# Graph layer with a segment sum over sorted edges: loop boundary at step 25, tall loads from step 48, tall ids turned in four rounds

## The chip, the cores and the metric

One core of a Trainium2 chip (trn2) runs the whole kernel in one launch. The metric is device time in microseconds (us), the median of three runs. The profile is of one further execution of the same program.

## What is computed

There are 6,250 nodes with 128 features, and 200,000 edges with 128 features each; `dst` gives the node an edge belongs to and is sorted. All is float32.

```python
agg = segment_sum(edge_attr, dst, 6250)               # 200000x128 -> 6250x128
h = relu(concat([x, agg, u[0] for every node]) @ W1 + b1)
y = h @ W2 + b2
out = layernorm(x + y)                                # per node, eps 1e-5
```

`dst` is drawn as 6250 * r^2 with r uniform, then sorted, so the low nodes have many edges each and the high nodes few. The edge features are 102.4 MB, almost all that has to be read.

## The kernel before

**Steps.** The edges, but for the first 320, are cut into 65 steps of 3,072. Step 0 takes the last 3,072 edges (the sparse end), step 64 the first (the dense end). Five steps make a lap; there are 13 laps. Each step has one load of 1,536 KB into one of five slots (`slots`, SLOTS = 5).

**Three load layouts** (`load`, L328 to L334). All three fill a slot in the same shape, 24 edges for each of 128 partitions; they differ in how many neighbouring edges a partition takes in a row. Up to step 29 it takes six (L334: four pieces of 3,072 bytes), from step 30 (DENSE) twelve (L332: two pieces of 6,144 bytes), from step 50 (TALL) all 24 (L330: one piece of 12,288 bytes). A layout is usable only where so long a run of sorted edges spans under 32 nodes; `judge` (L694) tests that in lap 8, and if the test fails `general` computes everything again another way.

**One step.** VectorE (DVE) builds two matrices of zeros and ones: `hot` (L615) from the local node numbers, in `edge_node`, and `row_hot` (L631), three steps ahead (AHEAD = 3). TensorE (PE) makes 96 products with 32 columns each, `level1` (L860), from `hot` and the slot into `rows_ps`; ScalarE (ACT) copies that to `rows` (L444); TensorE makes `level2` (L872) from `rows` and `row_hot` into `cols_ps`; VectorE adds that to `agg_t` (`add`, L641). `level1` of step t waits for the load (edges_in), for `hot` and for the copy of an earlier step. The load of step t, on SyncE's queue (SP), waits for `level1` of step t - 5 (L353), and in this order all 65 loads are issued; the stores of the result stand behind them on the same queue (L356 to L359).

**Two loops.** `sparse_lap` runs laps 0 to DENSE_LAP - 1, `dense_lap` the rest; TensorE and VectorE have each loop as real code with a lap register, ACT, POOL and SP are written out. In a sparse lap `level2` of a step comes after `level1` of the next, and row_hot, `level2` and `add` are 224 columns wide (COLS); in a dense lap `level2` comes in its own step and they are 128 wide (DENSE_COLS). Each lap also finishes one block of 512 nodes from the lap before: products L880, L886, L895, L904 on TensorE, residual, variance and normalise on VectorE (L653, L663 to L672, L678), the bias and the reciprocal deviation on GpSimd (POOL, L399, L408).

**Local node numbers.** At the start `dst_local` (L583) holds each run's node numbers less the run's lowest. TensorE turns them (L1004 for the six-edge steps, L1023 for the twelve-edge ones) and ACT and DVE copy them home into `edge_node` (L500, L595, L436). Those of the steps from TALL on are turned by VectorE itself: `turn_tall_ids` (L681) makes four transposes of 32 partitions (L687) into `tall_ids`, waits for them (`then`), makes two copies into `edge_node` (L691) and waits again. It stands in `sparse_lap` behind an If, at step 2 of lap 3 (TURN = 3):

```python
if j == 2:
    residual(lap - 1, lap - 1)
    with dve.If(lap == TURN):
        turn_tall_ids()
...
make_hot(t + AHEAD, j + AHEAD, None if mixed else False)
```

Steps whose first three hots are built ahead of a lap's end choose their width by an If (`mixed`, `make_row_hot`, L622 to L628).

**Semaphores.** A load counts 16 on its slot's semaphore as it lands, and `level1` waits for all 16.

Of the kernel before, what the change touches and what calls it, by code (L numbers as in the profile page):

```python
# [21 lines left out]
SPAN = 32  # L22
TILES = P // SPAN
# [12 lines left out]
LAP = 5  # L36
# [1 line left out]
HOTS = LAP  # L38
AHEAD = 3
SETS = (0, 1, 0, 1, 2)  # L40
DENSE_LAP = 6
DENSE = DENSE_LAP * LAP
TALL = 10 * LAP

TURN = 3

JUDGE = 8

GROUPS = 2
# [8 lines left out]
def residual_gnn_layer(nc, x, dst, edge_attr, u, w1, b1, w2, b2, out):  # L58
# [3 lines left out]
    steps = edges // STEP  # L62
# [8 lines left out]
    laps = steps // LAP  # L71
    width = max(nodes + COLS, chunks * BLOCK)
    assert feats == P and GROUPS * (steps - 1) == P and TURNS == RUN // 2 and 0 < rest_more and 0 < rest_even
    assert steps == laps * LAP and DENSE_LAP + 1 < laps - 2
    assert blocks == laps - 1 and 0 < last_even < last <= P and BLOCK - FIRST == P * (ROWS - 1)


# [10 lines left out]

    tall_steps = held - TALL
    tall_parts = GROUPS * tall_steps  # L90
# [21 lines left out]
    with ctx:  # L112
        def sb(name, shape, dt=F32):
            return ctx.enter_context(nc.sbuf_tensor(name, shape, dt))
# [4 lines left out]
        def sem(name):  # L119
            return ctx.enter_context(nc.semaphore(name))  # L120
# [7 lines left out]
        part = sb("part", [P, 1])  # L128
# [32 lines left out]
        tall_ids = sb("tall_ids", [P, RUNS, SPAN])  # L161
# [75 lines left out]
        ids_turned = sem("ids_turned")  # L237
        ids_copied = sem("ids_copied")
        wide_ids_copied = sem("wide_ids_copied")
        rows_turned = sem("rows_turned")  # L240
        row_node_made = sem("row_node_made")
        bases_made = sem("bases_made")
# [47 lines left out]
        def ids_home(k, s0, s1):  # L290

            return edge_node[:, s0:(s1 if s1 >= 0 else None):-1, k::SHARE, :].rearrange("p s g r -> p r s g")

        def tall_ids_home(part):
            return edge_node[part, held - 1:TALL - 1:-1, :, :].rearrange("p s c r -> p (c r) s")

# [5 lines left out]
        def by_steps(ids):  # L302
            return ids.rearrange("p r (s g) -> p r s g", g=GROUPS)
# [23 lines left out]
        def _(sp):  # L327
            def load(t):  # L328
                if t >= TALL:
                    sp.dma_start(slots[:, t % SLOTS, :, :].rearrange("p c x -> p (c x)"), edge_tall[steps - 1 - t]).then_inc(edges_in[t % SLOTS], 16)  # L330
                elif t >= DENSE:
                    sp.dma_start(slots[:, t % SLOTS, :, :].rearrange("p (b c) x -> p b (c x)", b=GROUPS), edge_wide[steps - 1 - t]).then_inc(edges_in[t % SLOTS], 16)  # L332
                else:
                    sp.dma_start(slots[:, t % SLOTS, :, :], edge_steps[steps - 1 - t]).then_inc(edges_in[t % SLOTS], 16)  # L334
# [92 lines left out]
        def _(act):  # L427
# [6 lines left out]
            def copy_wide_ids(k):  # L434
                act.wait_ge(ids_turned, SHARE + k + 1)
                A.activation(ids_home(k, TALL - 1, DENSE - 1), by_steps(wide_ids_ps[k][:, :, tall_parts:]), ACT.Copy).then_inc(wide_ids_copied, 1)  # L436

# [71 lines left out]
            for lap in range(laps):  # L509
                dense_lap = lap >= DENSE_LAP  # L510
                for j in range(LAP):
# [25 lines left out]
        def _(dve):  # L537
            V = nc.vector
            count = [0]

            def then(ins):
                count[0] += 1
                ins.then_inc(prep, 1)
                dve.wait_ge(prep, count[0])
# [36 lines left out]
            for c in range(SHARE):  # L581
                of = slice(HALVES * c, HALVES * (c + 1))
# [14 lines left out]
            def make_rows():  # L597

                dve.wait_ge(base_spread, 1)
                V.tensor_copy(base_col[:, :], base_col_ps)  # L600
                then(V.tensor_copy(base_all[:, :], base_all_ps))
                dve.wait_ge(rows_turned, 1)
                V.tensor_copy(row_node[:, held, :], span_row[:, :].broadcast_to([P, HALVES]))
                V.tensor_tensor(row_node[:, held - 1::-1, :].rearrange("p s h -> p h s"), row_ps,
                                base_all[:, :].unsqueeze(1).broadcast_to([P, HALVES, held]), ALU.subtract).then_inc(row_node_made, 1)
                dve.wait_ge(row_node_made, 1)

            def make_hot(t, j, dense_step):
                i = j % HOTS
                known = isinstance(t, int)  # L610
                if not (known and t < HOTS):

                    dve.wait_ge(level1_done, t - HOTS + 1)
                    dve.wait_ge(level2_done, t - HOTS + 1)
                V.tensor_tensor(hot[i][:, :, :],  # L615
                                edge_node[:, bass.ds(t, 1), :, :].rearrange("p o c r -> p (o c r)").unsqueeze(2).broadcast_to([P, RUNS, SPAN]),
                                iota[:, 0:SPAN].unsqueeze(1).broadcast_to([P, RUNS, SPAN]), ALU.is_equal).then_inc(hot_made, 1)
                if known and t == 0:
                    make_rows()
                make_row_hot(t, i, dense_step)  # L620

            def make_row_hot(t, i, dense_step):  # L622
                if dense_step is None:

                    with dve.If(t < DENSE):
                        make_row_hot(t, i, False)
                    with dve.If(t > DENSE - 1):
                        make_row_hot(t, i, True)  # L628
                else:
                    n = DENSE_COLS if dense_step else COLS  # L630
                    V.tensor_tensor(row_hot[i][:, :, 0:n],  # L631
                                    row_node[:, bass.ds(t, 1), :].rearrange("p o h -> p (o h)").unsqueeze(2).broadcast_to([P, HALVES, n]),
                                    iota[:, 0:n].unsqueeze(1).broadcast_to([P, HALVES, n]), ALU.is_equal).then_inc(row_hot_made, 1)
# [9 lines left out]
            def step_bases(t, n):  # L643
                return nc.values_load_multi_w_load_instructions(
                    bases[0:1, bass.ds(t, n)], engines=[dve.engine], min_val=0, max_val=nodes - 1,
                    skip_runtime_bounds_check_because="the vector engine keeps them in these bounds")[1]
# [31 lines left out]
                    done = V.tensor_scalar(row(i, r), row(i, r), moments[:, r, 0:1], rstd[:, r:r + 1], ALU.subtract, ALU.mult)  # L678
                done.then_inc(normed, 1)

            def turn_tall_ids():  # L681


                of = dst_local[0:SPAN, :, :].rearrange("s w e -> s (w e)").rearrange("s (p r) -> s r p", r=RUNS)
                for k in range(TILES):
                    b = k % GROUPS
                    done = V.transpose(tall_ids[k * SPAN:(k + 1) * SPAN, :, :], of[:, :, b * SPAN:(b + 1) * SPAN])  # L687
                then(done)
                for g in range(GROUPS):
                    part = slice(g * HALF, (g + 1) * HALF)  # L690
                    done = V.tensor_copy(tall_ids_home(part), tall_ids[part, :, g:tall_parts:GROUPS])  # L691
                then(done)

            def judge():  # L694

# [25 lines left out]
            def counts(lap):  # L721

                for j in range(-1, LAP + AHEAD + 1):
                    dve.compute_val(lap * LAP + j)
                for n in range(2):
                    dve.compute_val(lap + n)
                return step_bases(lap * LAP, LAP)

            def sparse_lap(lap):
                at = counts(lap)  # L730
                for j in range(LAP):
                    t = lap * LAP + j

                    mixed = not isinstance(lap, int) and j + AHEAD >= LAP
                    add(t, at[j], False)
                    if not isinstance(lap, int):
                        if j == 2:
                            residual(lap - 1, lap - 1)
                            with dve.If(lap == TURN):
                                turn_tall_ids()  # L740
                        elif j == 3:
                            variance(lap - 1, lap - 1)
                        elif j == 4:
                            normalise(lap - 1, lap - 1)
                    make_hot(t + AHEAD, j + AHEAD, None if mixed else False)

            def dense_lap(lap):
                at = counts(lap)
# [32 lines left out]
            dve.wait_ge(rest_done, 1)  # L781
            V.tensor_tensor(agg_t[:, 0:SPAN], agg_t[:, 0:SPAN], hid_ps[:, 0:SPAN], ALU.add).then_inc(added, 1)
            sparse_lap(0)
            with dve.Fori(1, DENSE_LAP) as lap:
                sparse_lap(lap)

            dve.wait_ge(first_in, 16)
            V.tensor_copy(edge_node[:, held, :, :].rearrange("p c r -> p (c r)"), first_int[:, :])
            with dve.Fori(DENSE_LAP, laps) as lap:
                dense_lap(lap)  # L790
# [48 lines left out]
        def _(pe):  # L839
# [181 lines left out]
            for k in range(SHARE):  # L1021
                for r in range(RUN):
                    done = T.transpose(wide_ids_ps[k][:, r, :], of[:, k * RUN + r::WIDE], ident[0:wide_parts, 0:wide_parts])  # L1023
                done.then_inc(ids_turned, 1)
            with pe.Fori(0, DENSE_LAP) as lap:
                sparse_lap(lap)
# [65 lines left out]
```

## Time and profile before

| | us |
|---|---|
| median of 3 runs | 275.88 (275.78 to 275.94) |
| the profiled execution's own time | 276.12 |
| its span, first to last instruction | 274.4 |
| PE busy | 213.2 (78%) |
| DVE busy | 177.2 (65%) |
| ACT busy | 50.8 (19%) |
| POOL busy | 41.5 (15%) |
| queue q1 (SP's loads and stores), share of 16 DMA engines | 95.9% |
| mean granted TensorE clock | 0.938 |

The mean rate of the DMA engines over the span is 401 GB/s. Busy shares are averages over stages; which engine or queue sets the end is read from the stages. Times in the rows below are us from the start of the span; L860 is line 860 of the kernel.

### The profile page before, as it was taken

The numbers are of one execution on the slowest core, as the hardware profiler recorded it, in microseconds if no ns is written. First come the engines' busy times: TensorE is split into PE (matmuls) and PEld (weight loads), VectorE is DVE, ScalarE is ACT, GpSimd is POOL, SyncE is SP. The second block draws the span as 40 slices with busy tenths as digits, with TensorE's granted clock in tenths as the row PEclk, the third lists the DMA queues.
The fourth block names the chain that finished last, engine by engine and source line by source line (L and its number), as shares of the span: only waits on it lengthen the run. The fifth ranks groups of instructions, "written<-read, shape, count | busy, mean of one in ns | idle before, by whom it ended". The sixth has DMA issues, their size and how long they took to land.

```text
span 274.4 us, 15313 instructions
## 1 busy us (share of the span) xinstructions
PE 213.2 (78%) x6767; PEld 168.7 (61%) x6767; DVE 177.2 (65%) x435; ACT 50.8 (19%) x100; POOL 41.5 (15%) x49
## 2 busy tenths in 40 slices
PE   0874899987886449999884789895898897867872
PEld 0763687855655347877653658674766676655751
DVE  7842285793674997596874436959928769465542
ACT  0410122311211201122210211322022212121210
POOL 6400020030210012040300200300303003030020
PEclk9998699999999859999999599999599999999997
DMA  7999999999999999999999999999999999999994
GB/s 252 391 396 401 400 401 404 402 401 405 402 406 402 401 402 402 404 401 415 416 418 409 416 412 414 421 415 416 418 426 428 422 425 432 418 430 422 429 393 174
DMA packets 28863, 110.06 MB, mean 401 GB/s; under 512 B 2008, under 2 KB 3374, under 8 KB 26926
## 3 DMA queue, kind: packets, MB, share of 16 engines
q1 hardware_dynamic: 25588, 105.83, 95.9%
q10 hardware_dynamic: 3258, 4.00, 4.0%
q8 instruction: 10, 0.16, 0.2%
q14 instruction: 7, 0.06, 0.1%
HBM read 106.63 MB, written 3.20 MB: 400 GB/s over the span
## 4 chain that ended last, share of the span: by engine, by line
PE 58%; issue 13%; DVE 12%; DMA 12%; POOL 1%; ACT 1%; DVEq 1%; POOLq 0%; ACTq 0%
PE rows_ps L860 31%; PE cols_ps L872 14%; DMA slots<-in_edge_attr 12%; PE hid_ps L904 4%; PE hid_ps L886 3%; DVE tall_ids L687 3%; PE hid_ps L895 3%; PE hid_ps L880 2%; ACT rows L444 1%; DVE hot L615 1%; DVE z L678 1%; DVE first_of_pair L570 1%; POOL rstd L408 1%; DVE dst_local L583 1%; DVE high L696 1%
## 5 line engine op out<-in xcount | busy, mean ns | idle before, releaser
L860 PE MATMUL rows_ps<-slots,hot 64*32 64x128 f32 x6240 | 113.4, 285 | 35.7 <-issue 23.4
L860 PEld LDWEIGHTS rows_ps<-slots,hot 64*32 64x32 f32 x6240 | 93.6, 110 | 53.5 <-issue 50.7
L641 DVE TENSOR_TENSOR agg_t<-agg_t,cols_ps 128x128 f32 (+1 forms) x65 | 21.5, 331 | 84.1 <-PE cols_ps L872 83.8
L872 PE MATMUL cols_ps<-row_hot,rows 128*128 128x128 f32 (+1 forms) x260 | 56.3, 341 | 11.4 <-ACT rows L444 6.3
L615 DVE TENSOR_TENSOR hot<-edge_node,iota 128x768 f32<-128x768 f32 x65 | 61.8, 952 | 2.5 <-issue 1.6
L444 ACT ACTIVATE rows<-rows_ps 128x256 f32<-128x256 f32 x65 | 25.0, 384 | 177.3 <-PE rows_ps L860 170.1
L872 PEld LDWEIGHTS cols_ps<-row_hot,rows 128*128 128x128 f32 x260 | 40.8, 198 | 25.3 <-ACT rows L444 13.1
L408 POOL TENSOR_TENSOR rstd<-var_eps,minus_half 128x4 f32<-128x4 f32 (+1 forms) x13 | 16.6, 1275 | 196.7 <-DVE var_eps L672 196.7
L631 DVE TENSOR_TENSOR row_hot<-row_node,iota 128x256 f32<-128x256 f32 (+1 forms) x65 | 38.4, 591 | 0.0
L399 POOL TENSOR_TENSOR z<-x_rows,b_all 128x512 f32<-128x512 f32 (+1 forms) x13 | 17.2, 1323 | 29.8 <-PE hid_ps L880 29.8
L678 DVE TENSOR_SCALAR z<-z,moments,rstd (+1 forms) x49 | 17.2, 410 | 1.1 <-POOL rstd L408 1.0
L464 ACT ACTIVATE x_t<-hid_ps 128x512 f32<-128x512 f32 (+2 forms) x13 | 13.2, 1017 | 8.4 <-PE hid_ps L880 8.4
L904 PE MATMUL hid_ps<-w_sb,hid 128*128 128x128 f32 x98 | 13.9, 283 | 0.5 <-ACT hid L475 0.5
L886 PE MATMUL hid_ps<-x_t,w1x 128*128 128x512 f32 (+1 forms) x26 | 13.4, 596 | 0.5 <-DVE agg_t L641 0.5
L904 PEld LDWEIGHTS hid_ps<-w_sb,hid 128*128 128x128 f32 x98 | 12.3, 191 | 2.0 <-issue 1.4
L475 ACT ACTIVATE hid<-hid_ps,bias 128x512 f32<-128x512 f32 (+2 forms) x13 | 8.5, 654 | 21.9 <-PE hid_ps L895 20.3
L895 PE MATMUL hid_ps<-agg_t,w1a 128*128 (+1 forms) x24 | 11.8, 574 | 0.5 <-DVE agg_t L641 0.5
L663 DVE BATCH_NORM_STATS2 stats<-z 128x6 f32 (+1 forms) x49 | 10.7, 279 | 0.0
L653 DVE TENSOR_TENSOR z<-z,hid_ps 128x512 f32 (+1 forms) x13 | 8.5, 653 | 1.6 <-PE hid_ps L904 1.6
L880 PE MATMUL hid_ps<-ident,x_rows 128*128 128x128 f32 x49 | 8.2, 289 | 0.8 <-issue 0.2
L687 DVE STREAM_TRANSPOSE tall_ids<-dst_local 32x768 f32<-32x768 f32 x4 | 8.3, 2072 | 0.0
L895 PEld LDWEIGHTS hid_ps<-agg_t,w1a 128*128 128x128 f32 x24 | 4.4, 189 | 5.5 <-issue 4.7
(119 smaller groups left out, 70.3 us busy)
## 6 DMA issues: line engine op xcount, KB each, us to landing
slots<-in_edge_attr SPq DMA_DIRECT2D x65, 1536.0 KB, 14.9
x_rows<-in_x ACTq DMA_DIRECT2D x11, 256.0 KB
out<-z SPq DMA_DIRECT2D x11, 256.0 KB
dst_int<-in_dst SPq DMA_DIRECT2D x1, 384.0 KB, 3.9
dst_int<-in_dst ACTq DMA_DIRECT2D x1, 384.0 KB, 4.6
x_rows<-in_x ACTq DMA_DIRECT2D x1, 192.0 KB
out<-z SPq DMA_DIRECT2D x1, 192.0 KB
rest_slot<-in_edge_attr ACTq DMA_DIRECT2D x1, 128.0 KB, 8.5
```

The source lines that it names most:

```text
L399: G.tensor_tensor(z[:, bass.ds(i, 1), 0:m, :].rearrange("p o r f -> p (o r) f"), x_rows[:, 0:m, :], b2_all[:, :].unsqueeze(1).broadcast_to ...
L408: G.tensor_tensor(rstd[:, 0:m], var_eps[:, 0:m], minus_half[:, 0:m], ALU.pow).then_inc(rstd_made, 1)
L444: A.activation(rows[i][:, :, :], rows_ps[i][:, :, 0:feats], ACT.Copy).then_inc(rows_copied, 1)
L615: V.tensor_tensor(hot[i][:, :, :], edge_node[:, bass.ds(t, 1), :, :].rearrange("p o c r -> p (o c r)").unsqueeze(2).broadcast_to([P, RUNS, ...
L631: V.tensor_tensor(row_hot[i][:, :, 0:n], row_node[:, bass.ds(t, 1), :].rearrange("p o h -> p (o h)").unsqueeze(2).broadcast_to([P, HALVES, ...
L641: V.tensor_tensor(cols, cols, cols_ps[:, 0:n], ALU.add).then_inc(added, 1)
L678: done = V.tensor_scalar(row(i, r), row(i, r), moments[:, r, 0:1], rstd[:, r:r + 1], ALU.subtract, ALU.mult)
L860: done = T.matmul(rows_ps[i][c * SPAN:(c + 1) * SPAN, h, 0:feats], hot[j][part, c * RUN + r, :], slots[part, j, c, r * feats:(r + 1) * fea ...
L872: done = T.matmul(cols_ps[:, 0:n], rows[i][:, h, :], row_hot[j][:, h, 0:n], start=(h == 0), stop=(h == HALVES - 1))
L886: T.matmul(hid_ps[:, 0:n], w1x[:, :], x_t[:, 0:n], start=True, stop=False)
L895: done = T.matmul(hid_ps[:, 0:n], w1a[:, :], agg_t[:, bass.ds(at, n)], start=False, stop=True)
L904: done = T.matmul(y_ps[:, r, :], hid[:, r * P:(r + 1) * P], w2_sb[:, :], start=True, stop=True)
```

## The change

DENSE_LAP goes from 6 to 5, so step 25 is the first with twelve edges in a row and lap 5 becomes the first dense lap; the first step with 24 in a row becomes 48 instead of 50. `turn_tall_ids` becomes one transpose for each call, and four Ifs in `sparse_lap` call it in laps 1, 2, 3 and 4, each time behind the make_hot of step 0, 1, 3 or 4 of the lap. The two copies home, with a wait ahead and one behind, stand between the two loops (`bring_tall_ids`). The shapes that follow from DENSE and TALL change with them: the six-edge ids copied home are those of 25 steps (300 elements a partition, not 360), the twelve-edge ones 23 steps (276, not 240), the tall ones 16 steps (384, not 336).

```diff
-DENSE_LAP = 6
+DENSE_LAP = 5
 DENSE = DENSE_LAP * LAP
-TALL = 10 * LAP
-
-TURN = 3
+TALL = 48
+
+TURN = 1
...
-            def turn_tall_ids():
+            def turn_tall_ids(k):
                 of = dst_local[0:SPAN, :, :].rearrange("s w e -> s (w e)").rearrange("s (p r) -> s r p", r=RUNS)
-                for k in range(TILES):
-                    b = k % GROUPS
-                    done = V.transpose(tall_ids[k * SPAN:(k + 1) * SPAN, :, :], of[:, :, b * SPAN:(b + 1) * SPAN])
-                then(done)
+                b = k % GROUPS
+                V.transpose(tall_ids[k * SPAN:(k + 1) * SPAN, :, :], of[:, :, b * SPAN:(b + 1) * SPAN]).then_inc(tall_turned, 1)
+
+            def bring_tall_ids():
+                dve.wait_ge(tall_turned, TILES)
                 for g in range(GROUPS):
                     part = slice(g * HALF, (g + 1) * HALF)
-                    done = V.tensor_copy(tall_ids_home(part), tall_ids[part, :, g:tall_parts:GROUPS])
-                then(done)
+                    V.tensor_copy(tall_ids_home(part), tall_ids[part, :, g:tall_parts:GROUPS]).then_inc(tall_home, 1)
+                dve.wait_ge(tall_home, GROUPS)
...
+            turned_at = {0: 0, 1: 1, 3: 2, 4: 3}
+
             def sparse_lap(lap):
...
                         if j == 2:
                             residual(lap - 1, lap - 1)
-                            with dve.If(lap == TURN):
-                                turn_tall_ids()
...
                     make_hot(t + AHEAD, j + AHEAD, None if mixed else False)
+                    if not isinstance(lap, int) and j in turned_at:
+                        with dve.If(lap == TURN + turned_at[j]):
+                            turn_tall_ids(turned_at[j])
...
             with dve.Fori(1, DENSE_LAP) as lap:
                 sparse_lap(lap)
+            bring_tall_ids()
```

## Rows read from the trace of the kernel before

**Rows 1.** The page: busy shares, rate in 40 slices, the load queue.
```profile
PE 213.2 (78%) x6767; PEld 168.7 (61%) x6767; DVE 177.2 (65%) x435; ACT 50.8 (19%) x100; POOL 41.5 (15%) x49
...
GB/s 252 391 396 401 400 401 404 402 401 405 402 406 402 401 402 402 404 401 415 416 418 409 416 412 414 421 415 416 418 426 428 422 425 432 418 430 422 429 393 174
...
q1 hardware_dynamic: 25588, 105.83, 95.9%
```
**Rows 2.** The page: the chain that ended last, by engine and by line.
```profile
PE 58%; issue 13%; DVE 12%; DMA 12%; POOL 1%; ACT 1%; DVEq 1%; POOLq 0%; ACTq 0%
PE rows_ps L860 31%; PE cols_ps L872 14%; DMA slots<-in_edge_attr 12%; PE hid_ps L904 4%; PE hid_ps L886 3%; DVE tall_ids L687 3%; PE hid_ps L895 3%; PE hid_ps L880 2%; ACT rows L444 1%; DVE hot L615 1%; DVE z L678 1%; DVE first_of_pair L570 1%; POOL rstd L408 1%; DVE dst_local L583 1%; DVE high L696 1%
```
**Rows 3.** Stretches: busy by engine, then clock, DMA share, GB/s.
```profile
42.00:122.00 80.00, 64.16 (x2065) 50.82 (x2064) 57.17 (x118) 14.51 (x27) 12.09 (x8) 0.94 1.03 403
134.00:200.00 66.00, 51.29 (x1647) 39.88 (x1646) 43.99 (x118) 11.40 (x23) 9.97 (x8) 0.90 1.02 416
208.00:262.00 54.00, 43.52 (x1576) 34.97 (x1582) 35.55 (x96) 10.97 (x23) 7.54 (x6) 1.00 1.01 425
...
186.00:196.00 10.00, 5.63 (x204) 4.48 (x203) 9.32 (x33) 1.84 (x3) 2.33 (x2) 0.84 1.02 420
...
243.00:250.00 7.00, 4.95 (x204) 4.12 (x204) 5.31 (x18) 1.57 (x4) 2.29 (x2) 1.00 1.00 425
...
88.00:99.00 11.00, 2.97 (x104) 2.52 (x104) 10.50 (x9) 1.45 (x2) 0.00 (x0) 0.77 1.03 402
...
67.00:80.00 13.00, 9.30 (x310) 7.33 (x309) 9.45 (x25) 2.23 (x5) 3.01 (x2) 1.00 1.03 402
```
**Rows 4.** Starts of level1: chain in laps 2 and 3, timeline in lap 11.
```profile
72.84 1.58 PE rows_ps L860 x95
...
76.73 1.58 PE rows_ps L860 x95
...
243.08 1.58 PE L860 MATMUL rows_ps<-slots,hot 64*32 64x128 f32 x96 [0.94 <-issue]
246.77 1.58 PE L860 MATMUL rows_ps<-slots,hot 64*32 64x128 f32 x96 [0.80 <-DMA slots<-in_edge_attr]
```
**Rows 5.** The page: issues of the loads, size and time to landing.
```profile
slots<-in_edge_attr SPq DMA_DIRECT2D x65, 1536.0 KB, 14.9
```
**Rows 6.** Timeline of lap 3: the turn, and what waited for it.
```profile
88.76 8.33 DVE L687 STREAM_TRANSPOSE tall_ids<-dst_local 32x768 f32<-32x768 f32 x4
...
99.72 1.67 PE L860 MATMUL rows_ps<-slots,hot 64*32 64x128 f32 x49 [7.67 <-DVE hot L615]
```
**Rows 7.** Groups of instructions, VectorE's part of a sparse step.
```profile
L615 DVE TENSOR_TENSOR hot<-edge_node,iota 128x768 f32<-128x768 f32 x65 | 61.8, 952 | 2.5 <-issue 1.6 <-DVE edge_node L691 0.4 <-ACT edge_node L500 0.2
...
L631 DVE TENSOR_TENSOR row_hot<-row_node,iota 128x448 f32<-128x448 f32 x30 | 19.6, 653 | 0.0
...
L641 DVE TENSOR_TENSOR agg_t<-agg_t,cols_ps 128x224 f32 x30 | 11.6, 386 | 38.3 <-PE cols_ps L872 38.1
```
**Rows 8.** Groups of instructions that bring ids home.
```profile
L436 ACT ACTIVATE edge_node<-rows_ps 128x240 f32<-128x240 f32 x2 | 1.3, 654 | 2.1 <-PE rows_ps L1023 2.0
L691 DVE COPY edge_node<-tall_ids 64x336 f32<-64x336 f32 x2 | 1.0, 483 | 0.0
...
L500 ACT ACTIVATE edge_node<-rows_ps 128x360 f32<-128x360 f32 x1 | 0.9, 882 | 0.0
```
**Rows 9.** Two loads in a row, then the instruction queue at 177 to 179 us.
```profile
L332 SPq DMA_DIRECT2D slots<-in_edge_attr x1: 368/368/368, 166.3 to 166.3; - x1
DMA to landing us min/median/max: 9.5/9.5/9.5
...
L332 SPq DMA_DIRECT2D slots<-in_edge_attr x1: 367/367/367, 169.4 to 169.4; - x1
DMA to landing us min/median/max: 11.9/11.9/11.9
...
q8 instruction: 1, 0.02, 3.5%
```

More of the change, by code:

```diff
@@ L73, in residual_gnn_layer @@
     assert feats == P and GROUPS * (steps - 1) == P and TURNS == RUN // 2 and 0 < rest_more and 0 < rest_even
-    assert steps == laps * LAP and DENSE_LAP + 1 < laps - 2
+    assert DENSE_LAP == TURN + TILES and steps == laps * LAP and DENSE_LAP + 1 < laps - 2
     assert blocks == laps - 1 and 0 < last_even < last <= P and BLOCK - FIRST == P * (ROWS - 1)
@@ L239, in residual_gnn_layer @@
         wide_ids_copied = sem("wide_ids_copied")
+        tall_turned = sem("tall_turned")
+        tall_home = sem("tall_home")
         rows_turned = sem("rows_turned")
```

## The prediction

> **What bounds the kernel now.** I read the page's busy shares first. TensorE at 78% and VectorE at 65% leave room, while the queue of loads and stores has 95.9% of all 16 DMA engines, at a rate that hardly moves from slice to slice except in two steps, near slices 19 and 30 [rows 1]. The chain of waits says something else: 58% TensorE, 12% VectorE, the four transposes of the tall ids among them with 3% [rows 2]. Which of the two is the bound decides the forecast, so I went to the stretches. While VectorE turns the tall ids, from 88 to 99 us, TensorE is busy for 2.97 of 11 us, and yet the DMA engines move 402 GB/s, as in the quiet stretch of 67 to 80 us [rows 3]. The loads run some 15 us ahead [rows 5], so the stall eats into landed or queued slots and the engines that move bytes never notice. A chain goes through an engine's wait even where the time is given back later; the rate shows that it is.
>
> Two more readings say that loads set the pace. In quiet laps `level1` starts 3.89 us apart in the six-edge part (72.84, 76.73) and 3.69 apart in the 24-edge part (243.08, 246.77), though its own work is 1.58 us, and one of these starts is released by the load itself [rows 4]. And 1,536 KB, which is 1.573 MB, at 402 GB/s take 3.91 us, at 425 GB/s 3.70 us [rows 3, 5]: the same spacing. So the time is the sum of the loads' transfer times, then a tail from the last `level1` to the last store, which the change doesn't touch.
>
> **The loads, the one term on the path.** The rate differs by layout: over the whole six-, twelve- and 24-edge parts 403, 416 and 425 GB/s, in quiet stretches 402, 420 and 425 [rows 3]. One load then takes, in the whole parts, 3.903, 3.781 and 3.701 us, and in the quiet stretches 3.913, 3.745 and 3.701 us. The whole parts hold the loads of x and of instructions too, so they dilute; the quiet ones are short (10 and 7 us), so they are noisy. Five loads (steps 25 to 29) go from six to twelve in a row: 5 x 0.122 = 0.61 us or 5 x 0.168 = 0.84 us. Two (48, 49) go from twelve to 24: 2 x 0.080 = 0.16 or 2 x 0.044 = 0.09. Together 0.77 us by the whole parts, 0.93 by the quiet stretches; I take the middle, 0.85 us, since each has an error of its own. Issue order and waits on SP stay: 65 loads, each behind the `level1` five steps earlier, the stores behind them.
>
> **The turn.** Removed from lap 3 is one block on VectorE, from the first transpose at 88.76 us to past the copies, for which `level1` waits 7.67 us [rows 6]. It costs nothing now (the rate above), so removing it gives nothing; were the loads not the bound, it would be worth that wait. Added are four transposes of 8.33 / 4 = 2.08 us, one in each of laps 1 to 4. A sparse step costs VectorE 0.95 + 0.65 + 0.39 = 1.99 us [rows 7]; with a transpose 4.07 us, 0.16 over one load's 3.91, once a lap, and the other steps of the lap give it back. Queued behind each transpose are the next `add` and the next hot; `level2` waits for the first, `level1` for the second, and three hots stand ready. The four Ifs are taken or passed sixteen times in all. I find no row for an If alone; nothing or a few tenths each, all on an engine that waits for `cols_ps` 38 us in the 224-wide steps [rows 7]. Zero, covered by the slots; were that cover gone, at most the 0.16 us and the tests would show, four times.
>
> **The copies between the loops.** The two tall copies were 0.483 us for 336 elements a partition [rows 8]; for 384, by length, 0.55 each, 1.10 us together. The wait ahead is for VectorE's own transposes; the wait behind holds the copy of the first ids, then the `add` of step 25 and the hot of step 28. TensorE's `level2` of step 26 waits for that `add`. It is 1.1 us and a few tenths of waits, against a block of 8.33 us and two such copies that the loads absorbed [rows 6, 8]: zero.
>
> **Lap 5 as a dense lap.** row_hot, `level2` and `add` shrink from 224 to 128 columns, which relieves VectorE and TensorE; neither sets the end: zero. `level2` now waits for ACT's copy in its own step, as in the seven dense laps, whose rate is undisturbed [rows 3]: zero. The first pass through the dense code moves forward by one lap with all its waits.
>
> **Ids at the start.** The six-edge copies shrink with 300/360 from 0.882 to 0.74 us, the twelve-edge ones grow with 276/240 from 0.654 to 0.75 [rows 8]. They lie ahead of the first `level1`, while five slots are being filled: zero, at most 0.2 us either way.
>
> **Sum.** 276.12 (the profiled execution) - 0.85 = 275.27 us; the median of the runs stands 0.24 lower, so 275.03 us. With the bounds 0.77 and 0.93, and 0.2 either way for the start, 274.75 to 275.3.
>
> That the layouts hold is worked out from the inputs, since a failed test would send everything through the general path: with the sorted `dst` of seed 0 the widest run of twelve-edge steps from step 25 on spans 31 nodes (step 25; under 32 is wanted) and that step as a whole 118 (128 columns); the widest tall run, step 48's, spans 25. Step 24 would have 32. I give that case nothing.
>
> **The rivals.** *The size of the pieces is not what changes the rate.* The two steps of the rate could come from the stage, not the layout. Then nothing on the path changes: 275.9 us. For it: the rate and the layouts change in the same trace only once each. Against: both steps stand where the layout changes, and the stages on either side do the same work (slices 28 to 30 go from 416 to 426 inside the dense loop [rows 1]). A chance of 0.10. The Trainium skill (DMA: Bandwidth & Descriptors, Specifications) speaks for this rival: it puts the least transfer for line rate at 512 B, by which pieces of 3,072 B would be at line rate already. The trace does not agree: 402 GB/s at 3,072 B, 425 at 12,288 [rows 3].
>
> *The chain is right.* Then the turn is worth the 7.67 us that `level1` waited [rows 6], less 1.1 us for the copies: 275.88 - 6.57 = 269.3 us. The 402 GB/s through the stall [rows 3] speak against it: 0.02.
>
> *A fetch of instructions hits the DMA engine that is last* (slower). A load counts as landed when all of its engines are done, so a delay on the latest engine delays everything after it. It happens before: the loads issued at 166.3 and 169.4 us land at 175.8 and 181.3, 5.5 us apart where 3.75 is usual; the next step's engines were then at work when the instruction queue fetched one block between 177 and 179 us, 3.5% of 16 engines for 2 us, so 1.1 us on one [rows 9]. The change moves the loop boundary and adds branches to VectorE's loop. If that puts one more block on the latest engine, it costs 5.5 - 3.75 = 1.75 us: 275.03 + 1.75 = 276.8 us, slower. It decides only if it falls on that one of 16 engines; from a second-latest it is absorbed in part. TensorE's code keeps its length. 0.09. The Trainium skill (Runtime: NRT & Kernel Launch, Instruction fetch mechanics) warns that a taken branch out of the fetched window forces a fetch, which speaks for such a block here; it also calls a block's crossing mostly hidden, which [rows 9] do not bear out.
>
> *The same, the other way.* The block at 177 us comes at another time or falls on another engine, and the latest is late by less: up to 1.75 us less, I take 1.5: 273.5 us. 0.08.
>
> *The new boundary drains the queue.* The transpose at the end of lap 4, the copies and TensorE's first pass through the dense code come together; if `level1` falls over 15 us behind, loads start late. The 8.33 us block did not do it. With one load a microsecond late 276.0 us; 0.03.
>
> **How the numbers follow.** The forecast keeps 0.68. A measurement of this kernel can tell 0.2%, 0.55 us, from no change, so faster means under 275.33 and slower over 276.43. Faster: the forecast but for its upper edge (0.63), the eased fetch and the chain: 0.73. Slower: the fetch and a part of the drained queue: 0.10. Between: 0.17. For 8 in 10 I leave out the chain (0.02), the eased (0.08) and the added fetch (0.09): 274.2 to 276.0, which holds the forecast with a margin of 0.55 us below its lower end for a fetch that is eased in part, and the case of no gain.
>
> **What would show it.** Right: 416 to 420 GB/s from about 110 us on, 425 from some 7 us earlier than now; `level1` starts of the last laps still 3.69 us apart and released by loads; VectorE's transposes apart by a lap, with no drop of the rate at any. Wrong: a rate that stays at 402 until 126 us (layout not the cause); a dip under 400 GB/s near lap 5 (queue drained); the last landing earlier or later by over 1 us than the loads' sum (a fetch on the latest engine).

## The result, and the profile after

The changed kernel takes 274.95 us (median of 11 runs) against 275.88 before; the ratio is 0.9965, with a 95% interval of 0.9954 to 0.9976. That is 0.93 us less, where 0.85 was forecast. Its profiled execution spans 273.2 us, before 274.4.

First the rate, by stretches of the changed kernel (busy time by engine, then granted clock, DMA share, GB/s):

```profile
42.00:107.00 65.00, 56.08 (x1858) 44.40 (x1858) 48.85 (x100) 12.66 (x25) 9.07 (x6) 1.00 1.03 403
112.00:122.00 10.00, 8.28 (x214) 5.50 (x212) 9.47 (x22) 2.44 (x4) 3.01 (x2) 1.00 1.01 413
134.00:200.00 66.00, 54.60 (x1803) 42.30 (x1808) 43.99 (x115) 13.43 (x25) 8.04 (x7) 0.93 1.02 418
202.00:262.00 60.00, 46.91 (x1748) 37.92 (x1750) 38.03 (x105) 11.32 (x24) 7.78 (x7) 1.00 1.01 425
```

The levels are those of before, 403, 416 and 425 [rows 3], and they have moved: 413 GB/s, a little under the 416 to 420 that the prediction named, stands at 112 to 122 us, a stretch that belonged to the 403 of before, and from 202 us on it is 425. The landings of the loads (issue plus time to landing) mark the borders more sharply: the last six-edge load lands at 109.1 us where it was 129.4, and the last twelve-edge one at 200.2 where it was 208.5. Nothing else in these rows explains the end: TensorE is no less busy.

The starts of `level1` (now L868) in the last laps, from the timeline of TensorE:

```profile
242.11 1.58 PE L868 MATMUL rows_ps<-slots,hot 64*32 64x128 f32 x96 [0.93 <-issue]
245.79 1.58 PE L868 MATMUL rows_ps<-slots,hot 64*32 64x128 f32 x96 [0.84 <-DMA slots<-in_edge_attr]
...
264.40 1.58 PE L868 MATMUL rows_ps<-slots,hot 64*32 64x128 f32 x96
```

They are 3.68 us apart and released by a load, as in [rows 4], and each comes about a microsecond earlier: 242.11 and 245.79 here, 243.08 and 246.77 there. The last one starts at 264.40; in the timeline of before it starts at 265.37, so 0.97 us of the 1.2 us in the spans lies ahead of it, in the loads, and 0.23 in the tail behind it. These are two single executions; the one of before was 0.24 us slower than its median.

VectorE's timeline shows the four transposes where the diff puts them, and the copies between the loops:

```profile
46.35 2.06 DVE L688 STREAM_TRANSPOSE tall_ids<-dst_local 32x768 f32<-32x768 f32 x1
66.47 2.07 DVE L688 STREAM_TRANSPOSE tall_ids<-dst_local 32x768 f32<-32x768 f32 x1
95.11 2.08 DVE L688 STREAM_TRANSPOSE tall_ids<-dst_local 32x768 f32<-32x768 f32 x1
118.92 2.08 DVE L688 STREAM_TRANSPOSE tall_ids<-dst_local 32x768 f32<-32x768 f32 x1
121.03 1.10 DVE L694 COPY edge_node<-tall_ids 64x384 f32<-64x384 f32 x2
```

The fetch of instructions beside a late load, as in [rows 9], is there too, one lap earlier. Two loads in a row by issue and time to landing, then the instruction queue from 158 to 160 us:

```profile
L334 SPq DMA_DIRECT2D slots<-in_edge_attr x1: 367/367/367, 147.2 to 147.2; - x1
DMA to landing us min/median/max: 8.4/8.4/8.4
...
L334 SPq DMA_DIRECT2D slots<-in_edge_attr x1: 368/368/368, 150.3 to 150.3; - x1
DMA to landing us min/median/max: 10.5/10.5/10.5
...
q8 instruction: 1, 0.02, 3.5%
```

The landings are at 155.6 and 160.8, 5.2 us apart. Before it was 5.5. A load of x (256 KB) falls into the same lap, so the lap as a whole is the better measure: its five landings take 20.7 us here and 20.8 before, those of a neighbouring lap without the delay 19.5 and 19.4. So the delay, 1.3 to 1.4 us, came one lap earlier, as the boundary does, and was hardly eased.

### The profile page after: what moved, and what is told of

It reads as the page before. It is cut to its first block, busy times and chain, and to the rows that moved or that the text cites. A ratio compares the mean times of both kernels' runs of the same rounds, so it can differ in the third digit from the quotient of the medians.

```text
span 273.2 us, 15327 instructions
## 1 busy us (share of the span) xinstructions
PE 213.4 (78%) x6767; PEld 168.1 (62%) x6767; DVE 175.8 (64%) x435; ACT 50.8 (19%) x100; POOL 40.9 (15%) x49
## 4 chain that ended last, share of the span: by engine, by line
PE 60%; issue 14%; DMA 13%; DVE 9%; ACT 1%; DVEq 1%; POOL 1%; POOLq 0%
PE rows_ps L868 32%; PE cols_ps L880 15%; DMA slots<-in_edge_attr 13%; PE hid_ps L894 4%; PE hid_ps L912 3%; PE hid_ps L903 3%; PE hid_ps L888 2%; ACT rows L446 1%; DVE z L680 1%; DVE tall_ids L688 1%; DVE first_of_pair L572 1%; DVE hot L617 1%; POOL rstd L410 1%; DVE dst_local L585 1%; DVE high L699 1%
## 5 line engine op out<-in xcount | busy, mean ns | idle before, releaser
L868 PE MATMUL rows_ps<-slots,hot 64*32 64x128 f32 x6240 | 112.5, 284 | 31.7 <-issue 27.5
L868 PEld LDWEIGHTS rows_ps<-slots,hot 64*32 64x32 f32 x6240 | 93.2, 110 | 48.8 <-issue 46.4
L880 PE MATMUL cols_ps<-row_hot,rows 128*128 128x128 f32 (+1 forms) x260 | 55.2, 337 | 14.3 <-ACT rows L446 7.3
L410 POOL TENSOR_TENSOR rstd<-var_eps,minus_half 128x4 f32<-128x4 f32 (+1 forms) x13 | 15.8, 1216 | 194.6 <-DVE var_eps L674 194.6
L633 DVE TENSOR_TENSOR row_hot<-row_node,iota 128x256 f32<-128x256 f32 (+1 forms) x65 | 37.5, 576 | 0.0
L680 DVE TENSOR_SCALAR z<-z,moments,rstd (+1 forms) x49 | 16.6, 398 | 1.1 <-POOL rstd L410 1.0
L894 PE MATMUL hid_ps<-x_t,w1x 128*128 128x512 f32 (+1 forms) x26 | 14.4, 638 | 0.5 <-DVE agg_t L643 0.5
L466 ACT ACTIVATE x_t<-hid_ps 128x512 f32<-128x512 f32 (+2 forms) x13 | 13.2, 1016 | 7.5 <-PE hid_ps L888 7.5
```

The source lines that it names most:

```text
L410: G.tensor_tensor(rstd[:, 0:m], var_eps[:, 0:m], minus_half[:, 0:m], ALU.pow).then_inc(rstd_made, 1)
L633: V.tensor_tensor(row_hot[i][:, :, 0:n], row_node[:, bass.ds(t, 1), :].rearrange("p o h -> p (o h)").unsqueeze(2).broadcast_to([P, HALVES, ...
L868: done = T.matmul(rows_ps[i][c * SPAN:(c + 1) * SPAN, h, 0:feats], hot[j][part, c * RUN + r, :], slots[part, j, c, r * feats:(r + 1) * fea ...
L880: done = T.matmul(cols_ps[:, 0:n], rows[i][:, h, :], row_hot[j][:, h, 0:n], start=(h == 0), stop=(h == HALVES - 1))
L894: T.matmul(hid_ps[:, 0:n], w1x[:, :], x_t[:, 0:n], start=True, stop=False)
```

## The experiments

My theory: only the layouts act on the time, through the DMA time of seven loads. Rivals: the turn in four rounds, the narrower lap 5, and a rate set by the stage instead of the pieces. All ratios are to the kernel before on the same chip.

**The parts one by one.** Four kernels.

The turn alone (from the changed kernel):

```diff
-DENSE_LAP = 5
+DENSE_LAP = 6
-TALL = 48
+TALL = 50
-TURN = 1
+TURN = 2
```

> The layouts and the loop boundary as before (25 changed to 30, 48 to 50), the tall ids turned in four rounds in laps 2 to 5 and brought home between the loops. If the loads' transfer times set the end, nothing changes: 275.9 us, ratio 1.000 within 0.002. If the chain of waits is right, the 7.67 us wait of level1 goes and 1.1 us of copies stays: about 269.3 us, ratio 0.976.

Measured: 275.94 us, ratio 0.9995 (0.9982 to 1.0008). With the layouts and the boundary of before, a wait of 7.67 us on the chain [rows 6] is worth nothing.

All but the layouts (the dense loop from step 25 and the four rounds stay; a constant of its own, TWELVE, is put in for DENSE at the load, the id copies and the test):

```diff
 DENSE = DENSE_LAP * LAP
+TWELVE = 30
-TALL = 48
+TALL = 50
...
-                elif t >= DENSE:
+                elif t >= TWELVE:
```

> The changed kernel (dense loop from step 25, turn in four rounds) with the load layouts of before: twelve in a row from step 30, 24 from step 50. If the pieces of the loads make the gain, it is gone: 275.9 us, ratio 1.000. If the narrower work of lap 5 or the turn makes it, it stays: 275.0 us, ratio 0.9965.

Measured: 276.15 us, ratio 1.0001 (0.9992 to 1.0009). The gain is gone; neither the four rounds nor the narrower lap 5 makes any of it.

The layouts alone, in the kernel before (the same constant, set to 25, and TALL = 48; loops and turn untouched):

> The kernel before (dense loop from step 30, turn in one block in lap 3) with only the layouts changed: twelve in a row from step 25, 24 from step 48. If the pieces make the gain, all of it is here: 275.0 us, ratio 0.9965, and the last landing some 0.9 us earlier. If the loop boundary or the turn is needed for it: 275.9 us.

Measured: 275.45 us, ratio 0.9971 (0.9961 to 0.9981): most or all of the gain. Its profiled execution was the slowest of its ten runs (276.69 us), and shows what can take the gain away again. Stretches of it:

```profile
160.00:165.00 5.00, 5.00 (x102) 3.88 (x103) 1.58 (x3) 0.38 (x1) 0.00 (x0) 0.50 0.99 383
165.00:170.00 5.00, 5.00 (x114) 3.63 (x113) 1.51 (x3) 1.07 (x2) 0.00 (x0) 0.89 0.95 354
170.00:175.00 5.00, 4.42 (x202) 3.67 (x202) 3.68 (x14) 0.64 (x2) 0.00 (x0) 1.00 0.91 326
```

Here the rate falls to 326 GB/s with the DMA share at 0.91. TensorE, which had been busy for 1.71 of the 5 us before these stretches, was busy all the time in the first two, at a granted clock of 0.50, its lower level of 1.2 GHz, in the first. It gave the slots back late: the next two loads were issued at 164.0 and 169.0 us and landed 4.9 and 6.0 us after the one before, where 3.77 is usual.

The turn back in one block (the changed kernel otherwise):

```diff
-TURN = 1
+TURN = 3
...
                             residual(lap - 1, lap - 1)
+                            with dve.If(lap == TURN):
+                                for k in range(TILES):
+                                    turn_tall_ids(k)
+                                bring_tall_ids()
...
-                    if not isinstance(lap, int) and j in turned_at:
-                        with dve.If(lap == TURN + turned_at[j]):
-                            turn_tall_ids(turned_at[j])
...
-            bring_tall_ids()
```

> The changed kernel with its four transposes and two copies put back into one block in lap 3. If only the loads count, it is as fast as the changed kernel: 275.0 us, ratio to before 0.9965. If the turn in four rounds gave the gain, it is back at 275.9 us, ratio 1.000, or beyond.

Measured: 276.71 us (275.19 to 278.36), ratio 1.0019 (0.9999 to 1.004). My theory missed: the loads have their new layouts and the gain is lost all the same. Stretches of this kernel, then of the changed one:

```profile
130.00:135.00 5.00, 4.51 (x127) 3.54 (x113) 1.45 (x9) 0.38 (x1) 0.00 (x0) 0.51 1.03 409
135.00:140.00 5.00, 4.03 (x73) 3.22 (x74) 1.81 (x5) 1.50 (x2) 2.27 (x2) 0.50 0.86 315
140.00:145.00 5.00, 4.20 (x189) 3.46 (x174) 3.76 (x9) 0.58 (x2) 0.03 (x1) 0.96 0.95 369
145.00:150.00 5.00, 5.00 (x116) 3.72 (x114) 1.51 (x3) 1.26 (x3) 0.00 (x0) 1.00 0.99 384
```

```profile
130.00:135.00 5.00, 3.09 (x66) 2.66 (x74) 1.64 (x4) 1.50 (x2) 2.09 (x2) 0.79 1.00 412
135.00:140.00 5.00, 2.74 (x91) 2.21 (x76) 2.17 (x6) 0.38 (x1) 0.02 (x1) 0.84 1.01 412
140.00:145.00 5.00, 5.00 (x103) 3.50 (x103) 1.58 (x3) 0.38 (x1) 0.00 (x0) 0.69 1.02 407
```

With one block the rate falls to 315 GB/s just after the first dense lap begins; with four rounds it keeps to 407 and more. The time from issue to landing tells how much is queued ahead of a load. For the twelve-edge loads, with one block and then with four rounds:

```profile
DMA to landing us min/median/max: 6.2/11.7/17.7
...
DMA to landing us min/median/max: 8.4/15.5/18.3
```

The shortest is 6.2 us with one block and 8.4 with four rounds; a load by itself takes 3.77, so with one block the queue ahead of it is nearly gone. The second theory: the block leaves TensorE behind, the first pass through the dense code stops it again, and when both come close together the five slots no longer cover them.

**Is it nearness?** Two kernels that move only the block: the one-block kernel with TURN = 2 (three laps ahead of its dense loop, as the kernel before has it), and the kernel before with TURN = 4 (two laps ahead).

> The one-block kernel (the changed kernel with the turn in one block) with its block in lap 2 instead of lap 3, three laps ahead of the dense loop, as in the kernel before. If the block in lap 3 lost the gain because TensorE was still behind when the first pass through the dense loop stopped it again and the load queue ran empty, the queue now stays filled and the gain is back: 275.0 to 275.3 us, ratio 0.9965 to 0.998, and no stretch under 400 GB/s between 120 and 160 us. If the block by itself costs time with these layouts, it stays at 276.2 to 276.7 us, ratio 1.002.

Measured: 275.22 us, ratio 0.9957 (0.9933 to 0.9982). The gain is back. (The interval is wide because the kernel before spread from 275.8 to 278.7 us on this chip.) Its rate in the first dense laps still dips once, to 377 GB/s, so one part of the expectation missed; the cover is just enough:

```profile
140.00:145.00 5.00, 4.52 (x108) 3.16 (x108) 1.58 (x3) 0.83 (x3) 0.00 (x0) 1.00 0.99 377
```

> The kernel before with its block moved from lap 3 to lap 4, two laps ahead of its dense loop in lap 6; layouts and boundary as before. If nearness of block and first dense pass empties the load queue, it is slower than before by the 1 to 2 us that the one-block kernel lost: 277 to 278 us, ratio 1.004 to 1.007, with a dip of the rate near 160 us. If the layouts or the earlier boundary lost it, 276.0 us, ratio 1.000.

Measured: 277.52 us, ratio 1.0034 (1.0008 to 1.0059). Slower than before, if by a little less than the ratio expected, with nothing changed but the lap of the block, and with the dip where it was expected:

```profile
155.00:160.00 5.00, 3.80 (x66) 3.09 (x67) 1.59 (x5) 1.49 (x2) 2.15 (x2) 0.50 0.86 319
160.00:165.00 5.00, 4.26 (x194) 3.71 (x173) 3.88 (x10) 0.38 (x1) 0.15 (x1) 0.86 0.88 321
```

So in these four kernels (the one-block kernel, the kernel before, and each with its block moved) the distance of block and boundary decides, with either layout. The times to landing show how. The first load issued behind the block has 10.2 to 10.5 us in all four. This time then grows from lap to lap. With three laps to go it reaches 16.4 us (block in lap 2) and 17.1 (the kernel before), with two laps 13.2 (block in lap 3) and 12.9 (in lap 4). The first dense pass takes 6.6 to 8.4 us from each: 8.0 and 8.9 are left with three laps, 6.2 and 6.3 with two. Three laps are no guarantee: the layouts-alone kernel has them too, and its slowest execution dipped.

The granted clock does not tell the four apart: over the 20 us from the first dense steps on (125 to 145, or 145 to 165 us) its mean is 0.74 in both kernels that lose, and 0.74 with the block in lap 2 (0.83 in the kernel before). What in the first dense pass stops TensorE was not taken apart: the profile calls those waits "issue" (2.46 and 0.97 us there in the one-block kernel, 3.00 and 1.77 in the changed one, so they are not longer where the gain is lost). In the kernel before the two longest begin at 143.7 and 149.6 us, and the instruction queue fetches a block at 143.7 and at 149.9; that the one is the other is argued, not shown. The fetches differ as well: both kernels that lose have five blocks within 22 us there, the others four, and the fifth over 20 us later. Whether that helps to empty the load queue or follows from it is open.

**How much do the pieces matter?** One line of the changed kernel, its `load`: every load in the six-edge layout, or every load in the 24-edge one.

```diff
-                if t >= TALL:
...
+                sp.dma_start(slots[:, t % SLOTS, :, :], edge_steps[steps - 1 - t]).then_inc(edges_in[t % SLOTS], 16)
```

> The changed kernel with every load in the six-edge layout (the bytes land in other places than the local ids say, so the sums are wrong; the work is the same). If the size of the pieces sets the time of a load, 23 twelve-edge loads grow from 3.76 to 3.91 us and 17 24-edge ones from 3.69 to 3.91: 23 x 0.15 + 17 x 0.22 = 7.2 us more than the changed kernel, about 282.2 us, ratio to before 1.022, and about 402 GB/s to the end. If the stage sets the rate, the time stays at 275 us and the rate still rises near 126 and 200 us.

Measured: 282.07 us, ratio 1.0192 (1.0142 to 1.0242), 7.1 us more than the changed kernel. That one was timed on another chip, and by the two ratios it is 6.3 us; the last load lands at 271.4 us in this profile and at 264.3 in the changed kernel's, which is 7.1 again. The rate of two late stretches:

```profile
150.00:200.00 50.00, 40.43 (x1402) 31.65 (x1385) 37.49 (x99) 10.08 (x19) 7.03 (x6) 0.97 1.03 402
208.00:262.00 54.00, 39.42 (x1430) 31.39 (x1411) 30.81 (x81) 10.60 (x22) 7.00 (x6) 1.00 1.03 402
```

The stage is the same, the pieces are not, and the rate stays at 402 GB/s. The rival of the stage is out.

> The changed kernel with every load in the 24-edge layout (the sums are wrong, the work is the same). If the size of the pieces sets the time of a load, 25 six-edge loads fall from 3.91 to 3.69 us and 23 twelve-edge ones from 3.76 to 3.69: 25 x 0.22 + 23 x 0.07 = 7.1 us less than the changed kernel, about 267.9 us, ratio 0.971, with 425 GB/s from the start, if TensorE keeps up through the sparse laps; less gain if the first pass through the dense loop then leaves the load queue empty. If the stage sets the rate, 275 us.

Measured: 277.59 us (275.65 to 278.93), ratio 1.0021 (0.9986 to 1.0057). The rate does what was expected, the time does not. Stretches, then the landing of the first 128 KB of the 320 edges that no step holds:

```profile
20.00:30.00 10.00, 1.73 (x6) 1.42 (x6) 0.79 (x6) 0.34 (x2) 0.00 (x0) 0.50 0.87 349
30.00:40.00 10.00, 9.57 (x301) 8.22 (x301) 3.08 (x6) 0.77 (x2) 0.00 (x0) 0.71 0.43 147
...
62.00:120.00 58.00, 51.09 (x1685) 40.40 (x1671) 46.10 (x105) 12.72 (x23) 10.49 (x7) 1.00 1.01 427
```

```profile
rest_slot<-in_edge_attr ACTq DMA_DIRECT2D x1, 128.0 KB, 22.4
```

427 GB/s in the sparse laps, so the pieces count there too. But the small loads on ACT's queue, which TensorE needs in lap 0, land late: `rest_slot` after 22.4 us, 8.7 in the changed kernel. From 20 to 30 us TensorE is busy 1.73 us of ten, no slot comes free (no edge load is issued between 16.2 and 34.9 us), and from 30 to 40 us the DMA engines are busy for 0.43 of the time. Two kernels separate start and pieces: 24-edge layout from step 5 on (`if t >= SLOTS`), and 24-edge layout for the first five alone (`if t >= TALL or t < SLOTS`).

> The changed kernel with the first five loads in the six-edge layout and all others in the 24-edge one (the sums are wrong, the work is the same). In the run with every load in 24-edge pieces the small loads on ACT's queue landed 14 us later and TensorE stood until they came. If that start was all that hid the gain, here rest_slot lands after some 9 us again and 20 loads fall from 3.91 and 23 from 3.76 to 3.69: 4.4 + 1.6 = 6.0 us less than the changed kernel, about 269 us, up to 270.5 if the first dense pass empties the load queue. If the longer pieces stop paying once they are many, 275 us or more.

Measured: 269.09 us, ratio 0.9765 (0.9735 to 0.9794); `rest_slot` after 8.6 us.

> The changed kernel with only its first five loads in the 24-edge layout, the others as changed (the sums are wrong, the work is the same). If long pieces on SP's queue hold back the small loads on ACT's queue, rest_slot lands after some 22 us, the load queue runs empty between 30 and 40 us, and the kernel is 6 to 8 us slower than the changed one: 281 to 283 us. If the start of the run with every load in 24-edge pieces had another cause, 274 to 275 us.

Measured: 281.73 us, ratio 1.0201 (1.0183 to 1.0218). One stretch and the landing:

```profile
30.00:40.00 10.00, 8.83 (x299) 7.26 (x299) 3.78 (x7) 0.77 (x2) 0.00 (x0) 1.00 0.53 179
```

```profile
rest_slot<-in_edge_attr ACTq DMA_DIRECT2D x1, 128.0 KB, 20.7
```

Both came out as stated: longer pieces pay about 6 us from step 5 on, and cost about 7 at the start (the last load lands 6.2 us earlier and 7.0 later than in the changed kernel). No kernel with right sums beats the changed one: the block in lap 2 has 0.9957, with an interval that holds 0.9965.

## Why the prediction was right, and where a step was wrong

*The bound.* Right: the rate, not the chain of waits, told where the end is set. The turn alone removed a wait that the chain showed and moved nothing (0.9995).

*The loads.* Right, in kind and size: 0.85 us forecast, 0.93 by the medians, 0.97 by the last `level1`. The layouts alone give it (0.9971), all else alone does not (1.0001), and the pieces set the rate with the stage held fixed (402 GB/s to the end with short ones). Load by load the size can be read more closely than from stretches: in the kernel before, from step 10 on, the median spacing of two landings is 3.919 us with six edges in a row, 3.772 with twelve and 3.699 with 24, and in the changed kernel it differs from these by 0.003 at most. Five times 0.147 and twice 0.073 are 0.88 us, between the two sums of the prediction. The 0.97 of two single executions, and 0.93 with an interval of 0.7 to 1.3 us, can't tell these sums apart.

*The turn.* This step failed, though the sum didn't show it. It priced the removal of the block at zero because the loads had absorbed the block before. That holds for a block three laps ahead of the dense loop. The same change moves the dense loop one lap nearer, and there the block costs the whole gain (1.0019; that it costs more is not shown, since the interval begins at 0.9999). With the dense loop at step 25, the four rounds, priced as having no part in the time, let the layouts' gain through: 0.9965 with them, 1.0019 with the block left in lap 3. A block one lap earlier does it too (0.9957). I priced each edit against the kernel before, and none against the other edits.

*The drained queue.* It did not happen in the changed kernel, so this run says nothing against its small chance. But its mechanism is real, as the block two laps ahead shows, and the reason given against it, that a block of 8.33 us "did not do it", does not hold. A cover is not used up by one stall; it is used up by the sum of those that come before TensorE has caught up. In the changed kernel, where the first dense pass comes alone and takes the time to landing from 17.4 to 8.4 us, the loads keep 407 GB/s there; with the block in lap 2 they fall to 377, in the layouts-alone kernel's slowest execution to 326, and with the block two laps ahead to 315 and 319.

*Copies, lap 5, start.* Zero each, and no run contradicts it: the boundary and the four rounds with the old layouts give 1.0001. The copies took 1.10 us as forecast.

*The fetch on the latest engine.* Neither way: it came one lap earlier and cost 1.3 us of its lap where it had cost 1.4. The price of 1.75 us was too high: by the laps, it held a part of the load of x. I had not foreseen that it would move; that the loop boundary moves it, and that the fetch is what delays the load, is not shown.

*The size of the pieces is not the cause.* Out, and with it the rule of the Trainium skill (DMA: Bandwidth & Descriptors, Specifications) as a price for this kernel: beyond its 512 B, pieces of 3,072 B ran at 402 and of 12,288 B at 427 GB/s in the same stage, and 40 loads in short pieces cost 7.1 us. The spacings also give an estimate for one piece. A load is 512, 256 or 128 pieces, so 32, 16 or 8 for each of 16 engines if they share them evenly; 16 fewer save 0.147 us and eight fewer 0.073, about 9 ns a piece either way.

## What to carry to other kernels

Where the DMA rate is flat through a stall, the stall is covered, whatever the chain of waits says; then count bytes, pieces and rate. But a cover of queued slots is shared by all stalls that lie close together: when a change moves one of them, price the pairs, not the edits. And look at what else travels beside the stream whose pieces you lengthen.

## What the runs showed that I had not expected

Longer pieces on one queue hold back small loads on another. With 24-edge pieces from the first load on, `rest_slot` on ACT's queue landed after 22.4 us against 8.7, and from 5 to 15 us that queue moved 0.15 MB against 0.48 in the changed kernel. The Trainium skill (DMA: Bandwidth & Descriptors, Queues, rings and completion order) says that a DMA engine takes turns between its queues packet by packet; longer packets on SP's side then leave ACT's side fewer turns, and these numbers agree in direction: pieces four times as long, 3.2 times fewer bytes. The packets of the two queues from 5 to 15 us, first with 24-edge pieces from the start, then in the changed kernel, agree more closely:

```profile
q1 hardware_dynamic: 367, 4.12, 96.8%
q10 hardware_dynamic: 329, 0.15, 5.2%
...
q1 hardware_dynamic: 1150, 3.43, 87.2%
q10 hardware_dynamic: 1000, 0.48, 16.7%
```

For each packet of SP's queue (q1), ACT's queue (q10) moves 0.90 and 0.87 packets, whatever the length of SP's.

The delay of 1.3 to 1.4 us beside a single fetched block (3.5% of 16 engines for 2 us) also came as a surprise, and was not made up by the end in either kernel: the loads behind it land at their usual spacing. Why it falls there was not tried.
